# Depthwise and pointwise conv as one polyphase filter on TensorE, with images taken through DRAM

## What was changed

The pixels of a block are split into four phases (even and odd rows and columns), so that an image is 18x18 positions of 4 phases. ScalarE writes q of all four sets, and k and v of the last, in this split form; SyncE stores each such image to DRAM and reads it back as 96 rows for each group of 8 channels (8 channels x 4 phases, at three column offsets). One stationary tile of 96x32 for each row offset then gives 8 outputs x 4 phases for 256 positions: 48 matmuls for an image (PC). Depthwise and pointwise weights are multiplied into these tiles by GpSimd during layer 0, stored to DRAM and read with each image. q goes through DRAM once more to come back with channels on partitions. k and v of the last set are turned by transposes (TC) in place of PW. The six other k and v blocks are wholly VectorE's, with two first taps by ScalarE. TB of the aggregated chains puts the pixels back in order while it copies.

```diff
-KV_SHIFTS = [(0, 0), (0, 1), (1, 0), (1, 1)]
-KV_MOVES = [0, 1, 1, 1, 1, 1, 1, 2]
-KV_PAIRS = [(d, m) for d, moves in enumerate(KV_MOVES) for m in range(moves)]
-KV_BLOCKS = [d for d, moves in enumerate(KV_MOVES) if moves]
-TENSOR_TAPS = [[y * TAPS + 2 * m + x for m in range(moves) for y, x in KV_SHIFTS] for moves in KV_MOVES]
-OTHER_TAPS = [[i for i in range(TAP_STEPS) if i not in done] for done in TENSOR_TAPS]
-SCALAR_TAPS = [taps[:1 if moves else 2] for taps, moves in zip(OTHER_TAPS, KV_MOVES)]
-VECTOR_TAPS = [taps[1 if moves else 2:] for taps, moves in zip(OTHER_TAPS, KV_MOVES)]
-
-CONV_STEPS = [sum(len(taps) + 1 for taps in VECTOR_TAPS[:d]) for d in range(len(KV_MOVES) + 1)]
-
-
-
-
-SHIFTS = [(0, 0), (0, 1), (2, 0), (3, 0)]
-MOVES = [(0, 0), (0, 1), (0, 3), (1, 0), (1, 2), (1, 4), (2, 1), (2, 3)]
-ROWS_Q = H + max(y for y, _ in MOVES)
-ROWS_QPAD = ROWS_Q + max(y for y, _ in SHIFTS) + 1
+
+
+IMAGES = [(0, 0), (1, 0), (2, 0), (3, 1), (3, 0), (3, 2)]
+PHASES = 4
+HB, WB = H // 2, W // 2
+BLOCKS = HB * WB
+HPB, WPB = HP // 2, HP // 2
+PIX = HPB * WPB
+REACH = 3
+GROUP_ROWS = DIM * PHASES
+ROWS_IM = REACH * GROUP_ROWS
+SPAN_IM = PIX - REACH + 1
+QIMAGES = [n for n, (j, t) in enumerate(IMAGES) if t == 0]
+CONV_BLOCKS = [d for d in range(2 * SETS) if (d // 2, 1 + d % 2) not in IMAGES]
+assert CONV_BLOCKS == list(range(len(CONV_BLOCKS)))
+
+SCALAR_TAPS = [list(range(2)) for _ in CONV_BLOCKS]
+VECTOR_TAPS = [list(range(2, TAP_STEPS)) for _ in CONV_BLOCKS]
+CONV_STEPS = [sum(len(taps) + 1 for taps in VECTOR_TAPS[:d]) for d in range(len(CONV_BLOCKS) + 1)]
+
+
+
+SHIFTS = [(0, 0)] * QUADS
+MOVES = [divmod(i, TAPS) for i in range(TAP_STEPS)]
+KV_SHIFTS = [(0, 0)] * QUADS
+KV_PAIRS = [(0, 0)]
+OF_IMAGES = sorted(IMAGES, key=lambda i: (i[1] > 0, i))
+KV_IMAGES = [2 * j + t - 1 for j, t in OF_IMAGES[SETS:]]
...
-        made = [(k, j, h) for k in ("TK", "TV") for h in range(2)] if s == 0 else [("PW", j, t, h) for t in (1, 2) for h in range(2)]
+        made = [(k, j, h) for k in ("TK", "TV") for h in range(2)] if s == 0 else aggregated[j]
         add(rank, ("VK", s, j), 8 * PASS, *made, *([("NUM",) + before + (g,) for g in range(3)] if before else []))
-        q = [("P1", j, 0, h) for h in range(2)] if s == 0 else [("CONVQ", j, h) for h in range(2)]
+        q = [("P1", j, 0, h) for h in range(2)] if s == 0 else [("QA", j)]
...
+            for n in range(len(IMAGES)):
+                sp.wait_ge(fused_made, n + 1)
+                sp.dma_start(fused[n], made_w[:, n % 2].rearrange("p f s a c m -> p f s (a c m)")).then_inc(fused_out[n % 2], 16)
...
+                elif step[0] == "IMW":
+                    n = step[1]
+
+                    for which, count in copies(*[("P1",) + IMAGES[n] + (h,) for h in range(2)]):
+                        sp.wait_ge(emptied[which], count)
+                    sp.dma_start(image[n], img[n % 2].rearrange("p f a b -> p (f a b)")).then_inc(image_out[n % 2], 16)
+                elif step[0] == "IMR":
+                    n = step[1]
+
+                    sp.wait_ge(image_out[n % 2], 16 * (n // 2 + 1))
+                    if n == 0:
+                        for i in range(2):
+                            sp.wait_ge(fused_out[i], 16 * len(range(i, len(IMAGES), 2)))
+                    else:
+                        sp.wait_ge(pc_done, n)
+                    rows = image[n].rearrange("(g c) (f i) -> (c f) g i", c=DIM, f=PHASES)
+                    for sx in range(REACH):
+                        sp.dma_start(im[sx * GROUP_ROWS:(sx + 1) * GROUP_ROWS, :, 0:SPAN_IM],
+                                     rows[:, :, sx:sx + SPAN_IM]).then_inc(im_in, 16)
+                    rows = fused[OF_IMAGES.index(IMAGES[n])].rearrange("(g c) f s m -> (c f) s g m", c=DIM)
+                    for sx in range(REACH):
+                        sp.dma_start(wc[sx * GROUP_ROWS:(sx + 1) * GROUP_ROWS].rearrange("p g a m -> p g (a m)"),
+                                     rows[:, sx]).then_inc(im_in, 16)
+                elif step[0] == "QB":
                     j = step[1]
 
-                    sp.wait_ge(qpad_done, 2 * (j + 1))
-                    if j:
-                        sp.wait_ge(convq_done, 2 * j)
-                    shift(shifted, qpad, ROWS_Q, SHIFTS, shifted_in)
+                    sp.wait_ge(pc_read, QIMAGES[j] + 1)
+                    sp.dma_start(mixed[j].rearrange("q p b -> p q b"),
+                                 mix[QIMAGES[j] % 2].rearrange("p (q b) -> p q b", b=BLOCKS)).then_inc(mixed_out, 16)
+                    sp.wait_ge(mixed_out, 16 * (j + 1))
+                    if j >= 2:
+
+                        sp.wait_ge(product, products(("NUM", 1, j - 2, 2)))
+                    sp.dma_start(q_agg[j % 2], mixed[j].rearrange("q p b -> (q p b)").rearrange("(p t) -> p t", p=P))\
+                        .then_inc(q_agg_in[j % 2], 16)
...
+                elif kind == "TC":
+                    _, j, t, h = step
+                    n = IMAGES.index((j, t))
+                    pe.wait_ge(pc_read, n + 1)
+                    for i in range(4):
+                        at = i * BLOCKS + h * P
+                        last = transpose(b[:, i * P:(i + 1) * P], mix[n % 2][:, at:at + P], ident[:])
...
-                elif step[0] == "CONVQ":
-                    _, j, h = step
...
-                elif step[0] == "KVC":
...
+                elif step[0] == "PC":
+                    n = step[1]
+                    pe.wait_ge(im_in, 16 * 2 * REACH * (n + 1))
+                    if n >= 2:
+
+                        pe.wait_ge(pc_read, n - 1)
+                    seen = im[:].rearrange("p g (a b) -> p g a b", b=WPB)
+                    for quad in range(HEADS_SET // QUADS):
+                        for dy in range(REACH):
                             for c in range(QUADS):
-                                rows = slice(h * H // 2, (h + 1) * H // 2)
-                                last = mm(scores[1][c * QUAD:(c + 1) * QUAD, h * HALF:(h + 1) * HALF],
-                                          wkv[:, KV_PAIRS.index((d, m)) * QUADS + c, :],
-                                          kv_shifted[:, c, rows, 2 * m:2 * m + W],
-                                          start=(m == 0), stop=(m == KV_MOVES[d] - 1))
-                    last.then_inc(kvc_done, 1)
+                                g = quad * QUADS + c
+                                last = mm(scores[n % 2][c * QUAD:(c + 1) * QUAD, quad * BLOCKS:(quad + 1) * BLOCKS],
+                                          wc[:, g, dy, :], seen[:, g, dy:dy + HB, 0:WB],
+                                          start=(dy == 0), stop=(dy == REACH - 1))
+                    last.then_inc(pc_done, 1)
...
+                    if (j, t) in IMAGES:
+                        n = IMAGES.index((j, t))
+                        if n >= 2:
+
+                            act.wait_ge(image_out[n % 2], 16 * (n // 2))
+                        rows2 = slice(PAD // 2 + h * HB // 2, PAD // 2 + (h + 1) * HB // 2)
+                        split = ps[:].rearrange("p (a y b x) -> p y x a b", y=2, x=2, b=WB)
+                        for y in range(2):
+                            fn(img[n % 2][:, 2 * y:2 * y + 2, rows2, PAD // 2:PAD // 2 + WB], split[:, y], ACT.Copy)
...
+                elif kind == "PC":
+                    n = step[1]
+                    j, t = IMAGES[n]
+                    act.wait_ge(pc_done, n + 1)
+                    if n >= 2:
+
+                        j2, t2 = IMAGES[n - 2]
+                        if t2 == 0:
+                            act.wait_ge(mixed_out, 16 * (j2 + 1))
+                        else:
+                            act.wait_ge(product, products(("TC", j2, t2, 1)))
+                    fn(mix[n % 2], scores[n % 2][:], ACT.Copy if t == 2 else ACT.Relu).then_inc(pc_read, 1)
+                elif kind == "TC":
+                    _, j, t, h = step
+                    act.wait_ge(product, products(step))
+                    dst = (k_t if t == 1 else v_t)[1][:].rearrange("p (f a) c -> p f a c", a=2)[:, :, h, 0:P]
+                    fn(dst, ps[:].rearrange("p (c f) -> p f c", f=PHASES), ACT.Copy).then_inc(read, 1)
...
+            for f in range(PHASES):
+                py, px = divmod(f, 2)
+                for m in range(PHASES):
+                    oy, ox = divmod(m, 2)
+                    y0, x0 = py - oy + 1, px - ox + 1
+                    seen = grid[:, :, y0:y0 + TAPS:2, x0:x0 + TAPS:2].rearrange("p n a s -> p n s a")
+                    last = v.tensor_copy(reach[:, :, f, :, :, m], seen)
+            last.then_inc(grid_step, 1)
+            pool.wait_ge(grid_step, 3)
+            steps = PHASES * REACH * REACH
+            for n in range(len(IMAGES)):
+                if n >= 2:
+                    pool.wait_ge(fused_out[n % 2], 16 * (n // 2))
+                v.tensor_tensor(made_w[:, n % 2].rearrange("p f s a c m -> p (f s a) c m"),
```

(145 more changed lines are left out.)

96 lines of the change are left out of this document (35 added, 61 removed).

## The computation

```python
qkv = _conv(x, w_qkv)                                    # 1x1, 512 -> 1536
agg = _conv(_conv(qkv, w_dw, groups=1536, pad=2),        # depthwise 5x5
            w_pw, groups=192)                            # pointwise, 8 -> 8 in a group
qkv = jnp.concatenate([qkv, agg], axis=1)
qkv = qkv.reshape(B, -1, 24, H * W)
q, k, v = relu(qkv[:, :, :8]), relu(qkv[:, :, 8:16]), qkv[:, :, 16:]
v = pad(v, one more row of ones)
vk = einsum("bhdn,bhen->bhde", v, k)
out = einsum("bhde,bhen->bhdn", vk, q)
out = out[:, :, :-1] / (out[:, :, -1:] + EPS)
return x + _conv(out, w_proj)                            # 1x1, 1024 -> 512
```

## Baseline

| | us |
|---|---|
| median of 3 runs | 611.07 |
| lowest, highest | 610.8, 611.69 |
| span of the profiled execution | 609.2 |
| TensorE busy | 571.9 (94%) |
| VectorE busy | 445.4 (73%) |
| ScalarE busy | 210.6 (35%) |
| GpSimd busy | 20.5 (3%) |
| chain that ended last: TensorE, VectorE, SyncE's queue, DMA | 71%, 17%, 6%, 3% |

### One profiled run, no edit

How to read it: one execution, slowest core, us unless ns; L and a number is a source line. 1 busy time by engine, 2 the same in 40 slices (tenths; PEclk the granted TensorE clock), 3 DMA queues, 4 the chain that set the end, 5 groups by cost and what they waited for, 6 DMA issues and landing times.

```text
span 609.2 us, 7664 instructions; the slowest of 8 cores (605.8 to 609.2 us)
## 1 busy us (share of the span) xinstructions
PE 571.9 (94%) x3044; PEld 332.9 (55%) x3044; DVE 445.4 (73%) x573; ACT 210.6 (35%) x356; POOL 20.5 (3%) x15
## 2 busy tenths in 40 slices
PE   0799999999999999999999759999999999999997
PEld 0344676666666667875544423454545555555563
DVE  4442677677667767663324949999999999999966
ACT  0310565665555565662204201421322222221000
POOL 0200000520000001000000000000000000000000
PEclk9999999999999999999999879999999999999999
DMA  8930200000000000000002850867067907680003
GB/s 235 281 139 2 103 1 2 34 1 1 1 0 2 1 1 1 0 1 2 0 1 47 201 125 1 186 146 196 15 141 153 220 0 157 137 185 2 1 0 138
DMA packets 14627, 43.56 MB, mean 72 GB/s; under 512 B 4608, under 2 KB 5376, under 8 KB 14208
## 3 DMA queue, kind: packets, MB, share of 16 engines
q1 hardware_dynamic: 13440, 40.98, 27.5%
q10 hardware_dynamic: 1152, 2.10, 0.9%
HBM read 14.42 MB, written 2.10 MB: 27 GB/s over the span
## 4 chain that ended last, share of the span: by engine, by line
PE 71%; DVE 17%; SPq 6%; DMA 3%; issue 2%; ACT 1%; POOL 0%; ACTq 0%; DVEq 0%
PE bank L480 10%; PE bank L501 10%; PE scores L617 9%; PE bank L490 8%; PE bank L529 8%; PE bank L591 7%; DVE side L956 6%; SPq L430 5%; DVE acc L956 5%; PE bank L518 5%; PE bank L471 5%; PE scores L633 4%; PE scores L650 2%; DMA u<-in_x 2%; PE bank L549 1%
## 5 line engine op out<-in xcount | busy, mean ns | idle before, releaser
L891 DVE TENSOR_REDUCE neg_max<-scores 128x1 f32<-128x1024 f32 x64 | 78.2, 1224 | 41.7 <-PE scores L617 40.1
L956 DVE SCALAR_TENSOR_TENSOR acc<-pad,dw_kv_sb,acc 128x1024 f32<-128x1024 f32 x80 | 102.1, 1277 | 6.3 <-ACT acc L659 6.3
L956 DVE SCALAR_TENSOR_TENSOR side<-pad,dw_kv_sb,side 128x1024 f32<-128x1024 f32 x72 | 91.9, 1276 | 0.0
L529 PE MATMUL bank<-x,w_sb 128*128 128x512 f32 x192 | 85.4, 595 | 2.2 <-ACT k_t L659 1.5
L659 ACT ACTIVATE probs<-scores,neg_max 128x1024 f32<-128x1024 f32 x64 | 71.4, 1116 | 38.6 <-DVE neg_max L891 36.8
L617 PE MATMUL scores<-k_st,q_st 128*128 128x512 f32 x256 | 80.1, 435 | 0.6 <-ACT probs L659 0.6
L490 PE MATMUL bank<-ident,probs 128*128 128x128 f32 x512 | 66.3, 272 | 0.5 <-DVE k_st L876 0.5
L490 PEld LDWEIGHTS bank<-ident,probs 128*128 128x128 f32 x512 | 59.3, 141 | 7.6 <-DVE k_st L876 0.7
L480 PE MATMUL bank<-u,wqk_sb 128*128 128x512 f32 x128 | 59.9, 616 | 3.3 <-ACT u L659 3.3
L501 PE MATMUL bank<-pt,vy 128*64 128x256 f32 x512 | 58.8, 382 | 0.6 <-DVE pt L896 0.6
L529 PEld LDWEIGHTS bank<-x,w_sb 128*128 128x128 f32 x192 | 35.4, 190 | 43.7 <-issue 41.6
(11 more groups left out here) (80 smaller groups left out, 502.3 us busy)
## 6 DMA issues: line engine op xcount, KB each, us to landing
kv_shifted<-pad SPq DMA_DIRECT2D x112, 144.0 KB, 3.3
shifted<-qpad SPq DMA_DIRECT2D x64, 153.0 KB, 3.4
w_sb<-in_w SPq DMA_DIRECT2D x4, 768.0 KB, 7.8
u<-in_x SPq DMA_DIRECT2D x4, 512.0 KB, 7.5
wqk_sb<-in_w0qk SPq DMA_DIRECT2D x4, 512.0 KB, 8.2
x<-in_x SPq DMA_DIRECT2D x1, 2048.0 KB, 12.7
wproj_sb<-in_wproj SPq DMA_DIRECT2D x1, 2048.0 KB, 18.5
out<-y ACTq DMA_DIRECT2D x8, 256.0 KB, 2.1
```

Source lines behind the costliest of these rows:

```text
L529: last = mm(b[:], w1_sb[:, k, t, :], x1[:, k, h * HALF:(h + 1) * HALF], start=(k == 0), stop=(k == CB - 1))
L891: v.tensor_reduce(neg_max[:, n % 4:n % 4 + 1], scores[n % 2][:], AX_X, ALU.max, negate=True)\
L956: v.scalar_tensor_tensor(dst, pads[d % 2][:, ty:ty + H, tx:tx + W], dw_kv_sb[:, d, taps[i]:taps[i] + 1], so_far, ALU.mult, ALU.add).then_i ...
```

## Timing with the edit

The kernel now needs 5.3% more time.

The kernel after the change took 643.12 us (median of 4 runs, 642.99 to 644.1), the kernel before 610.93 us beside it (4 runs). The ratio is 1.0532, with a 95% interval of 1.0517 to 1.0547: 5.3% slower. On another chip, in a later session, it was 643.53 us against 610.49 us, ratio 1.0544 (1.0528 to 1.056).

The account below looks back on a forecast made before the run. VectorE was taken to bound the kernel: start 328.8 us plus taps 166, sums 7, head chains 18 and projection sums 14 gave 534; waits 6 gave 540, tail 57 gave 597, profile to runs 2 gave 599 us, range 585 to 613.

Parts of the forecast that it names:

- What TensorE is spared: Layer 1, TensorE: q records (58.2 us) and key/value records (17.0 us) go, six images add 33 us; net 42 us less.
- What VectorE is spared: Layer 1, VectorE: 159 taps become 138 (25 us) and eight sums six (2.3 us); last block ready at 534 us.
- the counts and costs: VectorE from 328.8 us: 138 taps at 1.2, sums 7, five head chains 18, 24 projection sums 14 us.
- some 6 us of new waits for images: VectorE ahead of its last block: waits for images add some 6 us to 534, giving 540 us.
- an 8.8 us gap behind shifted copies: TensorE, working in order, stood 8.8 us behind the shifted copies in the earlier kernel; this gap mostly goes.
- the strongest way to the other side: Six image chains each cost TensorE and VectorE 4 us beyond the allowance: about 623 us; slower by over 0.2% had 0.20.
- What follows the last block: Tail: set 2's aggregated chain 11, projection 29, two chains 11, transposes 2, last sum and store 4 us: 57 us.
- From the profile to the median: Between profile and runs: 2 us added to 597 us, for 599 us.

## Looking back

### Why the prediction was wrong

The forecast was 599 us, faster by 2%; the kernel took 643.1 us, 44 us more. **The main cause is the place of the image filters in TensorE's fixed order.** The scheduler that makes the order assumes 8 us from a finished block to its image in SBUF; the trace shows about 20 us. With that one number set to 20, and all transfers and operations unchanged, the kernel took 608.5 us (one launch) where the change had a median of 643.5 us on the same chip: 35 us. The number also moves a few small steps in VectorE's order, by two taps at most. With both orders untouched and the reads of the last five images left out, VectorE's longest wait ahead of its last block fell from 14.7 to 1.3 us, so it came from TensorE's wait for those reads and not from VectorE's own order.

- **What TensorE is spared.** Forecast: 58.2 + 17.0 us go and about 33 us come. Right at the full clock: an undelayed filter took 5.39 us, six would be 32 us. As it ran they took 45.1 us; the five that started behind an idle TensorE took 7.6 to 8.7 us each.
- **What VectorE is spared.** Forecast: last block ready at 534 us without waits. With the order corrected it was ready at 540.7 us, with the change as it is at 565.4 us. VectorE's waits up to there sum to 5.3 and to 30.4 us; without them both are 535 us, so the counts and costs were right.
- **The step that failed: "some 6 us of new waits for images", which gave 540.** The waits were 30.4 us. VectorE, which also works in order, stood 13.0 us before the first chain's VK (a 0.3 us step on a TensorE result) and 14.7 us before a projection sum, 27.7 us, both behind a filter on TensorE that waited for its reads. I had read the same mechanism in the kernel before, an 8.8 us gap behind shifted copies, and wrote that it mostly goes. It came back larger: where 16 transfers between SBUF tiles stood, a write and then six reads of 2.5 MB stand, about 20 us. I named it as the strongest way to the other side, with 4 us for each image; the first two cost about 14 each. With the first two filters alone moved back the last block was ready at 541.1 us and the kernel took 616 to 620 us, so these two waits are most of the loss.
- **What follows the last block, a second step that failed.** Forecast 57 us, measured 76.6 us. My sum had set 2's aggregated chain, 29 us of projection and set 3's two chains, and had left out the two last filters, which also run there: TensorE waited and filtered until 575.5 us before it could begin the set's pointwise step, and then for 15.4 us more (7.8 of wait, 7.6 of filter) in the middle of the chain. At the full clock and without waits the two are 10.8 us. With all filters moved the tail was 65.9 us, 9 us above the forecast, with both filters (10.8 us) in it. With the reads of the last five images left out it was 56.6 us, though one filter of 5.4 us is still in it, so the other terms of the sum were about 6 us too large. The place in the order is not all of the wait here: all images share one buffer, and the sixth, whose write was issued by 545 us, was read only from 575.7 us on, when the fifth filter had ended. A second buffer was not tried. The forecast kept the images' latency apart from the tail, and they are the same engine's time.
- **The sum of the misses.** 565.4 in place of 540 is 25.4 us, 76.6 in place of 57 is 19.6 us; together 45 us. From the profile to the median I had allowed 2 us and it was 1 us, which leaves the miss of 44 us.
- **What it was not.** With the reads of the last five images left out and the change's own order, cores at their usual clock spanned 605 to 612 us, against 633 to 642 us in the changed kernel and 603 to 611 us in the one before, so filters, split copies and the order of the sets did not make it slower than the kernel before. With the weight tiles stored so that a row is read as one run of 6,144 bytes, and not 16 of 384, such cores still spanned 632 to 641 us: an image's three weight reads were issued in 1.7 us in place of 5.3, their landing stayed near 12 us, and from write to filter the first image took 18.9 us in place of 19.5 in the mean of the cores.
- **The clock made it worse.** Between 345 and 430 us the granted clock was 0.77 to 0.78 of 2.4 GHz in the mean, where the kernel before had 0.77 from 355 to 370 us and 1.00 from there on. Filters behind a wait took 7.6 to 8.7 us, the one without 5.39. With the order corrected the clock was 0.87 to 0.96 there and TensorE waited 0.4 and 0.7 us ahead of the first two filters (at 351.8 and 386.6 us), which ran in 5.39 us. Over the cores of that launch the second took 5.39 us on all eight, and the first on six; on the two others it took 6.1 and 8.4 us. The Trainium skill says in "TensorE: Matmul & The Clock Gate", Part 1: the default state is the throttled one of 1.2 GHz, and activity releases it. The trace agrees, with 5.39 us against up to 8.69 us for the same 48 matmuls. How much of the 35 us is clock and how much is waiting was not measured apart. The correction changed both: TensorE's waits for the reads fell from 47.5 to 8.9 us, and the mean clock rose from 0.94 to 0.96, where the kernel before had 0.99.

Left open: whether the change with a corrected order is faster than the kernel before. One launch took 608.5 us against 609.8 to 612.3 us, which is too little to say so.

### What to carry to other kernels

Where engines work through a fixed order, the latency that its maker assumes for a transfer is part of the kernel: measure it in the first trace, and look at the small step of another engine that is placed behind the waiting one, for that engine stands as long with its own work ready. When work moves from a full engine to a chain of transfers, take the chain's length from write to last landing, with bytes and not just the number of transfers, and ask of each link what independent work the order holds ahead of it. Ask as well when each read may start: with one buffer it waits for the work on the one before. And count the moved work again in the tail, where nothing hides it.

### What the runs showed of the hardware

Longer runs helped the issue, and no gain in landing can be told. When the runs of the weight reads grew from 384 to 6,144 bytes, the first image's three reads of 576 KB in all were issued in 1.5 to 2.8 us and not 3.6 to 5.9 us, over the eight cores. The cores' medians from issue to landing were 11.8 to 12.3 us and not 11.9 to 12.7 us, behind 1.9 MB of image on the same queue. The Trainium skill, "DMA: Bandwidth & Descriptors", Specifications, puts the least transfer for line rate at 512 bytes. In these traces runs below and above that mark landed alike, within the spread of the cores. What set the 12 us was not tested.

The changed kernel and the one with the corrected order do the same work. The mean clocks of their cores were 0.94 and 0.96, and their slowest cores spanned 642.0 and 606.6 us. A mean clock lower by a few hundredths came with long idle stretches of TensorE, and the mean alone would have hidden filters that took 1.6 times as long.
